# A decoder layer: a new program order between the projections and the first turn, moments by group, a shorter root

## The diff under test

Four parts. The order of the programs of TensorE, ScalarE and VectorE changes between the last projected group and the first turn, with other banks of PSUM to suit; two of the four short filters, and group 0's gates, stand between substitution rounds of the second half, and the context work of group 0 stands behind the output projection. The sums are taken in twelve units of group and source, and moments per group over all four sources. GpSimd copies the statistics of each group as they are ready. The reciprocal root takes eight instructions in place of ten, with a first step of higher order.

```diff
             t = nt1[:, 0:n]
             own(dve.tensor_scalar(y.bitcast(I32), a.bitcast(I32), -0.5, RSQRT_GUESS, ALU.mult, ALU.add))
-            for i in range(3):
-                own(dve.tensor_tensor(out=t, in0=y, in1=y, op=ALU.mult))
-                own(dve.scalar_tensor_tensor(out=t, in0=t, scalar=-0.5, in1=a, op0=ALU.mult, op1=ALU.mult))
-                own(dve.scalar_tensor_tensor(out=y, in0=t, scalar=1.5, in1=y, op0=ALU.add, op1=ALU.mult))
+            own(dve.tensor_tensor(out=t, in0=y, in1=y, op=ALU.mult))
+            own(dve.scalar_tensor_tensor(out=t, in0=t, scalar=ROOT_SCALE, in1=a, op0=ALU.mult, op1=ALU.mult))
+            own(dve.scalar_tensor_tensor(out=t, in0=t, scalar=ROOT_LINEAR, in1=t, op0=ALU.add, op1=ALU.mult))
+            own(dve.scalar_tensor_tensor(out=y, in0=t, scalar=ROOT_CONST, in1=y, op0=ALU.add, op1=ALU.mult))
+            own(dve.tensor_tensor(out=t, in0=y, in1=y, op=ALU.mult))
+            own(dve.scalar_tensor_tensor(out=t, in0=t, scalar=-0.5, in1=a, op0=ALU.mult, op1=ALU.mult))
+            own(dve.scalar_tensor_tensor(out=y, in0=t, scalar=1.5, in1=y, op0=ALU.add, op1=ALU.mult))
...
+            solve_columns(0, 0, 6)
             mask_products(NG - 2, 0)
-            solve_columns(0, 0, 13)
             gate_sums(NG - 1)
             norms(NG - 1)
             mask_products(NG - 2, 1)
-            solve_columns(0, 13, 18)
-            for r in range(2):
-                mask_products(NG - 1, r)
-            solve_columns(0, 18, CH - 1)
+            solve_columns(0, 6, 9)
+            mask_products(NG - 1, 0)
+            solve_columns(0, 9, 11)
+            mask_products(NG - 1, 1)
+            solve_columns(0, 11, CH - 1)
...
-            source_sums(3, 0, B, 1)
-            source_moments(3, 0, B)
-            solve_columns(1, 0, CH - 1)
-            source_sums(0, 0, B, 2)
-            rotate_keys(0)
-            source_moments(0, 0, B)
...
+            solve_columns(1, 0, 20)
+            subtract_applied(1, 0)
+            solve_columns(1, 20, 24)
+            subtract_applied(1, 1)
+            solve_columns(1, 24, CH - 1)
+            source_sums(0)
+            subtract_applied(2, 0)
+            subtract_applied(2, 1)
+            source_sums(1)
+            source_sums(2)
+            subtract_applied(3, 0)
+            subtract_applied(3, 1)
+            source_sums(3)
...
+            scale_delta(0)
+            scale_delta(1)
+            subtract_applied(1, 2)
+            subtract_applied(1, 3)
+            source_sums(4)
+            source_moments(0)
+            subtract_applied(2, 2)
+            subtract_applied(2, 3)
+            source_sums(5)
+            source_logits(0)
+            subtract_applied(3, 2)
+            subtract_applied(3, 3)
+            source_weights(0)
+            mixture(0)
+            source_moments(1)
+            source_sums(6)
+            mixture_stats(0)
+            source_sums(7)
+            source_sums(8)
+            gated(0)
+            scale_delta(2)
+            scale_delta(3)
+            source_sums(9)
+            source_sums(10)
+            x1_norm(0)
+            rotate_keys(0)
+            source_moments(2)
+            source_sums(11)
+            source_moments(3)
...
-            ct(0)
-            xat(0)
-            values(0)
-            keys(0)
-            pe.wait_ge(s["vc_ready"], NG)
-            pe.wait_ge(s["short_ready"], NG)
+            pe.wait_ge(s["vc_ready"], 2)
+            pe.wait_ge(s["short_ready"], 2)
...
+            v_transposed(2)
             solve_block(1, 2)
             solve_block(1, 3)
+            xat(0)
             apply_solved(2, 2)
             apply_solved(2, 3)
+            st_transposed(0)
+            source_gate(0)
             solve_block(2, 2)
             solve_block(2, 3)
+            source_logits(0)
             apply_solved(3, 2)
             apply_solved(3, 3)
+            short_filter(2)
             solve_block(3, 2)
             solve_block(3, 3)
+            v_transposed(3)
+            st2_transposed(0)
             outputs(2)
             outputs(3)
+            output_gate(0)
+            short_filter(3)
+            output_z(0)
             outputs_transposed(2)
             outputs_transposed(3)
+            ct(0)
             ont(0)
             wo(0)
+            values(0)
+            keys(0)
```

More of the change, by code:

```diff
@@ L29 @@
 RSQRT_GUESS = float(0x5F3759DF)
+ROOT_SCALE, ROOT_LINEAR, ROOT_CONST = 0.6127939803706879, -2.0433169680284378, 1.8766160755226635
 WB = {}
@@ L144, in decoder_kernel @@
         sumq = sb("sumq", [128, NP])
+        sums_of = wtap[:, :, :].rearrange("p t n -> p (t n)")
+        sum_all = sums_of[:, 0:B * 4 * H].rearrange("p (b k h) -> p b k h", b=B, k=4)
+        ssq_all = sums_of[:, B * 4 * H:2 * B * 4 * H].rearrange("p (b k h) -> p b k h", b=B, k=4)
         sm1 = sb("sm1", [128, NP])
@@ L276, in settle @@
             eng.sem_inc(settled[who], 1)
+        UNITS = ((0, 3, 1, 0, 0), (1, 3, 1, 4, 0), (0, 0, 2, 8, 0), (1, 0, 2, 0, 2), (0, 2, 1, 8, 3), (1, 2, 1, 12, 3),
+                 (2, 3, 1, 0, 4), (2, 0, 2, 8, 6), (3, 3, 1, 4, 7), (3, 0, 2, 8, 8), (2, 2, 1, 0, 7), (3, 2, 1, 4, 9))
         block = stack.enter_context(nc.Block())
@@ L285, in decoder_kernel @@
         FIRT_BANKS = (0, 3)
+        VT_BANKS = (4, 5, 2, 2)
+        SHORT_BANKS = (6, 7, 3, 3)
+        OUTPUT_BANKS = (4, 5, 4, 5)
+        OT_BANKS = (0, 3, 6, 7)
         @block.sync
@@ L453, in stats_of @@
                 pool.tensor_copy(st2[:, :, 4:8], st_all[:, bass.ds(g * G, G), 12:16]).then_inc(s["st2v_ready"], 1)
[L455 to L458, removed]
+            for g in range(NG):
+                pool.wait_ge(s["stats_ready"], g + 1)
                 stats_of(g)
@@ L570, in v_transposed @@
             def v_transposed(g):
+                if g == 2:
+                    pe.wait_ge(s["fir_c"], CHUNKS)
                 if g >= 2:
-                    pe.wait_ge(s["vc_ready"], g - 1)
-                transposes(4 + g % 2, src[:, g * G:g * G + G, 3, :]).then_inc(s["vt_ps"], 1)
+                    pe.wait_ge(s["vc_ready"], g)
+                transposes(VT_BANKS[g], src[:, g * G:g * G + G, 3, :]).then_inc(s["vt_ps"], 1)
             def short_filter(g):
                 pe.wait_ge(s["vc_ready"], g + 1)
-                if g >= 2:
-                    pe.wait_ge(s["short_ready"], g - 1)
+                if g == 2:
+                    pe.wait_ge(s["delta_ready"], 2)
+                if g == 3:
+                    pe.wait_ge(s["short_ready"], 3)
                 for b in range(G):
                     for i in range(SHORT):
-                        last = pe.matmul(bank(6 + g % 2)[:, b, :], v_columns[g % 2][:, b, i:i + L],
+                        last = pe.matmul(bank(SHORT_BANKS[g])[:, b, :], v_columns[g % 2][:, b, i:i + L],
                                          diag_short[:, i, :], start=(i == 0), stop=(i == SHORT - 1))
@@ L587, in _ @@
             keys_transposed(NG - 1)
-            for r in range(2):
-                products(NG - 1, r)
+            products(NG - 1, 0)
             pe.wait_ge(s["kb_c"], NG + credit["kb_c"])
             pe.wait_ge(s["kh_cready"], NG)
+            fir_transposed(0)
+            fir_transposed(1)
+            products(NG - 1, 1)
             pe.wait_ge(s["dve_const"], 2)
-            fir_transposed(0)
             fir(2)
-            fir_transposed(1)
+            fir(3)
             pe.wait_ge(s["v_kept"], NG + credit["v_kept"])
@@ L598, in _ @@
             v_transposed(0)
-            fir(3)
             fir_transposed(2)
+            fir_transposed(3)
             v_transposed(1)
@@ L603, in _ @@
             fir(4)
-            fir_transposed(3)
-            v_transposed(2)
+            fir_transposed(4)
+            fir(5)
             short_filter(1)
[L607 to L610, removed]
+            fir_transposed(5)
             fir(6)
-            fir_transposed(5)
-            short_filter(3)
+            fir_transposed(6)
             fir(7)
-            fir_transposed(6)
             fir_transposed(7)
@@ L620, in xat @@
                 pe.wait_ge(s["onc_ready"], g + credit["onc_ready"])
+                pe.wait_ge(s["delta_ready"], 1)
                 transposes(0, xt).then_inc(s["xat_ps"], 1)
@@ L784, in apply_solved @@
                     pe.wait_ge(s["r_ready"], m - 1)
+                if n == 1 and g >= HG:
+                    pe.wait_ge(s["oc_ready"], g - HG + 1)
                 solved = u_of(slice(0, CH * n), g)
@@ L792, in outputs @@
             def outputs(g):
-                dst = ps[(2, 3, 4, 5)[g]]
+                dst = ps[OUTPUT_BANKS[g]]
                 pe.wait_ge(s["u_ready"], g // HG * HG * NC + (NC - 1) * HG + g % HG + 1)
[L795 to L798, removed]
+                pe.wait_ge(s["r_ready"], (g // HG + 1) * HG * (NC - 1))
                 solved = u_of(slice(0, 128), g)
@@ L806, in outputs_transposed @@
                 pe.wait_ge(s["oc_ready"], g + 1)
```

(122 more changed lines are left out.)

68 lines of the change are left out of this document (9 added, 59 removed).

## The computation

```python
q, k, v = (silu(conv4(x @ W)) for W in (Wq, Wk, Wv))        # beta = sigmoid(x @ Wb)
inv = inverse(I + strict_lower(kb @ k.T))                   # per chunk of 32, column by column
delta = delta_rule(q, k, v, beta)                           # substitution over 4 chunks
local_long, local_short = conv64(v), conv5(v)
def head_stats(x):                                          # x: (B, L, H, 32)
    mean = x.mean(-1); var = ((x - mean[..., None]) ** 2).mean(-1)
    return stack([mean, var, abs(x).mean(-1), sqrt((x * x).sum(-1))], -1).mean(2)
stats = concat([head_stats(t) for t in (local_short, local_long, delta, v)], -1)
p = clip_and_renormalise(softmax((gelu([x, stats] @ Wg1 + bg1) @ Wg2 + bg2) / softplus(temp)))
o = mixture(p, local_short, local_long, delta, v) + static * sigmoid(x @ Wres) * local_short
og = sigmoid(gelu([x, head_stats(o), head_stats(v)] @ Wog1 + bog1) @ Wog2 + bog2)
x1 = layernorm(x + rmsnorm(o * og) @ Wo)
x2 = layernorm(x1 + cross_attention(x1, ctx))               # rotated keys and queries, decay mask
out = layernorm(x2 + top2_of_8_experts(x2))
```

## Baseline

| | |
|---|---|
| time, median of 3 | 508.71 us (496.21 to 508.84) |
| profiled execution | 500.7 us, span 499.0 us, mean granted clock 0.833 |
| TensorE busy | 386.7 us (77%) |
| VectorE busy | 329.0 us (66%) |
| ScalarE busy | 151.9 us (30%) |
| GpSimd busy | 41.6 us (8%) |

### Profiler output for the unedited kernel

How to read it: one execution, slowest core, us unless ns; L and a number is a source line. 1 busy time by engine, 2 the same in 40 slices (tenths; PEclk the granted TensorE clock), 3 DMA queues, 4 the chain that set the end, 5 groups by cost and what they waited for, 6 DMA issues and landing times.

```text
span 499.0 us, 8380 instructions
## 1 busy us (share of the span) xinstructions
PE 386.7 (77%) x2952; PEld 278.5 (56%) x2952; DVE 329.0 (66%) x1110; ACT 151.9 (30%) x255; POOL 41.6 (8%) x116
## 2 busy tenths in 40 slices
PE   0979997389965799980347798988987979887993
PEld 0545664358953799940133465655465645664662
DVE  1143576989999872729645766758875488777535
ACT  1233342205346013150212244223432233413330
POOL 6000004800830000000000000000000000000000
PEclk9989999659977557565559599988998789998997
DMA  6460202259925000000000000000200000000000
GB/s 235 125 186 5 43 0 65 68 123 287 199 65 110 20 3 3 3 0 1 1 22 21 22 1 0 22 1 1 64 2 22 1 0 22 0 1 0 24 2 21
DMA packets 48585, 22.29 MB, mean 45 GB/s; under 512 B 17785, under 2 KB 47649, under 8 KB 48545
## 3 DMA queue, kind: packets, MB, share of 16 engines
q1 hardware_dynamic: 32032, 13.40, 10.4%
q10 hardware_dynamic: 16512, 8.39, 6.2%
HBM read 18.64 MB, written 3.15 MB: 44 GB/s over the span
## 4 chain that ended last, share of the span: by engine, by line
PE 45%; DVE 42%; issue 7%; ACT 2%; DMA 2%; DVEq 1%; SPq 0%; ACTq 0%
PE bank L486 9%; PE bank L750 5%; PE bank L742 5%; PE bank L774 5%; DVE inv L1324 4%; DVE prod L1322 4%; PE bank L468 4%; PE bank L787 3%; DVE as_t L1541 3%; DVE nt L1251 2%; DVE nt L1252 2%; DVE as_t L1363 2%; DVE as_t L1354 2%; PE bank L520 2%; DVE as_t L1446 2%
## 5 line engine op out<-in xcount | busy, mean ns | idle before, releaser
L750 PEld LDWEIGHTS bank<-w_sb,as_t 128*128 128x128 f32 x512 | 62.5, 198 | 23.7 <-issue 19.6
L750 PE MATMUL bank<-w_sb,as_t 128*128 128x128 f32 x512 | 65.4, 284 | 5.0 <-ACT as_t L1068 5.0
L1068 ACT ACTIVATE as_t<-bank,cb 128x512 f32<-128x512 f32 x64 | 43.3, 687 | 81.8 <-PE bank L742 66.5
L742 PE MATMUL bank<-as_t,w_sb 128*128 128x512 f32 x128 | 66.1, 644 | 0.0
L1541 DVE SCALAR_TENSOR_TENSOR as_t<-bank,as_t 128x128 f32<-128x128 f32 x128 | 36.0, 343 | 29.0 <-PE bank L750 23.5
L486 PE MATMUL bank<-wtap,xc_pad 128*128 128x384 f32 x128 | 48.9, 530 | 6.4 <-DVE wtap L1268 6.4
L468 PE MATMUL bank<-ident,as_t 128*128 128x128 f32 (+1 forms) x64 | 12.1, 319 | 39.2 <-DVE as_t L1461 16.7
L486 PEld LDWEIGHTS bank<-wtap,xc_pad 128*128 128x128 f32 x128 | 25.1, 205 | 23.9 <-DVE wtap L1268 6.8
L742 PEld LDWEIGHTS bank<-as_t,w_sb 128*128 128x128 f32 x128 | 24.0, 206 | 19.9 <-issue 18.5
L468 PEld LDWEIGHTS bank<-ident,as_t 128*128 128x128 f32 (+1 forms) x64 | 7.4, 146 | 46.0 <-DVE as_t L1461 19.4
L1312 DVE TENSOR_TENSOR as_t<-bank,masks 128x512 f32 (+1 forms) x32 | 20.0, 688 | 18.2 <-PE bank L520 18.2
(11 more groups left out here) (221 smaller groups left out, 637.0 us busy)
## 6 DMA issues: line engine op xcount, KB each, us to landing
toep<-taps_long ACTq DMA_DIRECT2D x8, 1024.0 KB, 8.1
toep<-x SPq DMA_DIRECT2D x8, 256.0 KB, 2.8
early<-x SPq DMA_DIRECT2D x4, 256.0 KB, 4.7
w_sb<-w SPq DMA_DIRECT2D x1, 1024.0 KB
w_sb<-w SPq DMA_DIRECT2D x2, 512.0 KB
blocks<-as_t SPq DMA_DIRECT2D x16, 64.0 KB, 2.1
early<-blocks SPq DMA_DIRECT2D x2, 512.0 KB, 4.9
inverses<-inv SPq DMA_DIRECT2D x2, 512.0 KB, 5.2
```

Source lines behind the costliest of these rows:

```text
L742: pe.matmul(ps[4 + half][:, :], w1_sb[:, e, half * 128:half * 128 + 128], x2_c.rearrange("p b t -> p (b t)"), start=True, stop=True).then_ ...
L750: last = pe.matmul(bank(6 + e % 2)[:, b, :], hid[:, e % 2, half, b * L:(b + 1) * L], w2_sb[:, e, half, :], start=(half == 0), stop=(half = ...
L1068: act.activation(hid[:, e % 2, half, :], ps[4 + half][:, :], ACT.Relu, bias=c_of("b1", 2 * e + half)).then_inc(s["hid_ready"], 1)
```

## A guess before measuring

From the last projected group to the first turn, no engine was taken as full: the engines wait for each other in turn. The sum was 508.7 - 38 (order, net of moves) - 4 (root) = 467 us, 8 in 10 between 452 and 485.

## Measured

Run time went down by 4.3%.

The kernel after took 475.92 us (median of 4, 472.86 to 483.29) against 502.68 us for the kernel before (median of 4, 496.21 to 508.84). The ratio is 0.9574, 95% interval 0.9506 to 0.9642; it leaves out the runs in which the mean granted clock was lower (508.71 and 508.84 us before, 483.29 after), so it compares 475.0 us with 496.4 by their medians, a gain of 21 us.

A forecast was written before the change was run, and what follows sets the result against it.

The forecast's parts named there:

- term of the root: Reciprocal root: two instructions fewer, 0.4 us with the gap; ten fewer per turn, partly on the path, 4 us over the turns.
- term of the order: Last projected group to first turn: earlier substitution and shorter tail, net of work moved in, save 38 us.
- the tail: After substitution, before the mixture statistics' transpose: group 0's gate runs inside the second half's substitution, saving 20 us.
- what moves in: Filters and transposes between substitution rounds, context work after output projection, 10 us of VectorE work before first queries; 7 us off.
- The head: Before substitution: gate sums wait behind six inverse columns, not thirteen, and TensorE's path is shorter; substitution starts 25 us earlier.
- The rival: Substitution: interleaving on in-order queues delays twelve rounds 4 us each, TensorE at low clock; about 515 us, chance 0.02 (slower).

## Afterwards

### Why the prediction was right in its range and its side, and wrong in what carries the gain

The forecast was 467 us in a range of 452 to 485; the kernel took 475.9. Faster by over 2% was right. The forecast gain was 42 us off a time of 508.7; measured were 27 us by the medians (502.7 to 475.9), and 21 between the runs that the ratio compares (496.4 to 475.0). That the time lay in the range is in part luck: taken off 496.4, the same sum would have said 454. The mechanism was right in part only: both terms of the sum were mis-sized, one to either side.

**The main cause of the measured outcome is the shorter reciprocal root on VectorE, which was taken for a side term of 4 us.** With the short root alone in the kernel before, the kernel took 486.7 us against 498.7 (ratio 0.971); with the rest of the change alone (the new order of the engines' programs, with moments by group) it took 496.6 against 498.7, and in a second measurement 498.0, ratios 0.996 and 1.005; with both, 474.7 to 475.9 (0.955 and 0.957). So in 14 runs without the shorter root there was no gain beyond the noise. The root gave 12 us by itself. The order earned its some 11 us only beside it.

**The term of the root was mis-sized: 4 us said, 12 measured.** The step multiplied ten instructions a turn by 0.2 us and took part of them to be on the path. The turns are the last 200 us, from the first expert product on. There the trace with the short root alone shows 31 instructions fewer, about 6.2 us with their gaps, and 12.7 us less time. The rest went with TensorE's clock: the same 963 matmuls kept TensorE busy 5.5 us less, at a mean granted clock of 0.96 in place of 0.93. Two other traces had the same mean clock of 0.95; in them the turns took 207.3 us with the old root and 202.3 with the short one. So about 5 us are the instructions themselves. Putting the old root back into the turns of the kernel after lengthened them from 196.9 to 207.3 us, with the first expert product within 0.6 us.

That the root brings the higher clock is likely and not shown step by step. The four traces with the old root in the turns read 0.93 to 0.95 there, and of the six with the short root five read 0.96 to 0.98 and one 0.95. In the third turn of the kernel before, the score products (queries by keys) waited 2.88 us for VectorE and ran at half clock (2.08 us for eight products); with the short root alone they waited 0.40 us and took 1.16. But in the three other traces with the old root in the turns they waited 2.16 to 2.65 us and took 1.16 too.

TensorE: Matmul & The Clock Gate, a page of the Trainium skill, says in its Part 1 that the array's clock follows how busy TensorE has recently been, and has only the half and the full level. The two levels agree with these traces (granted clock 0.50 behind the wait of 2.88 us, 1.00 behind the one of 0.40). The busy time alone did not tell the level here: TensorE was busy 35.23 of 36 us in the second half of substitution both with a mean clock of 0.50 and with one of 0.62.

**The term of the order was mis-sized: 38 us said, 13 measured.** The sum took 25 us for an earlier start of substitution, 20 us for the tail behind it, and 7 us off for what moves in. The head was nearly right: substitution started 21.7 us earlier. The step that failed most is the tail. It said that group 0's gate would run inside the substitution of the second half. Only the source gate does: the transpose of the mixture's statistics, on which the output gate waits, still came after the last round, and TensorE still idled 10.7 us ahead of it where it had idled 16.7. That transpose came 30.0 us earlier, so the tail gave 8.3 us. What moved in cost 17.0 us where 7 were said. Of these, 7.9 were lost up to the first norm, where outputs, a short filter and further sums now stand between the gate and the projection, and 6.3 between that norm and the rotation of the first queries, behind the moments of two groups. The last 2.8 were lost up to the first expert product, where the first scores, late by 4.18 us, and the products behind them took 7.2 us at a clock of 0.53 in place of 4.0 at 1.00. So 21.7 and 8.3 less 17.0 leaves 13.0.

Moving the moments of two groups behind the first scores changed nothing by the medians (475.6 us): the work costs the same on either side. With two short filters put back ahead of substitution, it started 9.5 us later and the first expert product came 4.7 us later, so a start won early is worth about half of itself here.

**The rival named the right mechanism, the clock, but not when it acts.** It said that the interleaving could leave TensorE at the low clock and give back what was won. In two traces of the new order with the old root this is what happened: the granted clock was 0.50 from 162 to 198 us, the first expert product came at 280 us as in the kernel before (281), and the gain was nil. With the short root parts of that stretch ran at 2.4 GHz. Why is not settled. Not the old root alone: one kernel with it ahead of the turns and the short one in them also found the higher clock, with its first expert product at 270.3 us, in the fastest of its five runs. And not the moment at which the second half starts: with the moments moved it started at 162.95 us, later than the 162.84 of the old root, and at the full clock.

VectorE: DVE Perf Modes, a page of the Trainium skill, says under "The TRN2 errata" that an operation on SBUF operands pays a fixed latency for each instruction, so that many small tiles pay it many times. The trace agrees: root instructions on 128x4 took 0.16 us each and those on 128x16 0.17, so at these sizes their count is what the root costs.

### What to carry to other kernels

In a chain of many tiny instructions, count them all over the whole program, and look at the engine that waits for them: TensorE's clock may change with them, and then they are worth more than their own time (here 12.7 us for 31 instructions of 0.2 us). A new program order should be costed milestone by milestone up to the point where both programs are the same again (here the first expert product), not up to where its first gain shows: 30 us at the gate were 13 at that point. When work is to run inside another phase, look for the one operation that must wait for the end of that phase. And when one change has two parts, measure each alone before the gain is given to the larger diff.

### What the runs showed of the hardware that was not expected

- The granted clock of one stretch can repeat closely, and then be another. With the old root and the new order it was 0.50 from 162 to 198 us in two separate executions, whose first expert products came at 280.03 and 280.05 us, though TensorE was busy 35.2 of 36 us. A third execution of the same program up to there, on another chip, read 0.62 and came to that product at 270.25 us. Two executions of the kernel after read 0.70 and 0.62.
- A fully busy TensorE is not a fast one: in the second half of substitution before, a round of 64 products of 32x32 took 3.62 us at a granted clock of 0.50 or 2.21 us at 1.00, with no idle time between rounds.
- A wait of 2.2 to 2.9 us ahead of the same eight products was followed by the half clock in two traces (2.88 and 2.28 us) and by the full clock in three (2.65, 2.60 and 2.16 us).
- The two parts of the change don't add up: 12 us for one, 2 or none for the other, and 21 to 24 for both.
